# Attention scores in four 32-row strips and four PSUM banks, with the row maximum subtracted on GpSimd

## What was changed

The scores of a tile are written to four PSUM banks instead of three. A product takes 32 rows (two heads) of the query and of the keys, and the key blocks shrink to 154 columns for each of the two halves; each bank holds 2 x 154 columns of scores, and, in banks 0 and 1 behind them, half of the attention output. In bank 2 the logits lie behind the scores. Because the banks are shared, the scores wait for the scaled attention output of the step before (`o_ready`) and for the copied logits, and the product with V waits for the copied scores (`s_out`). ScalarE copies all 1,232 scores of a row to SBUF, VectorE takes the minimum there, GpSimd subtracts, and ScalarE exponentiates all in one instruction. GpSimd normalises both layer norms (a subtraction and a multiplication in one instruction), which were ScalarE's. The loops of the attention stage are written out on TensorE, VectorE, ScalarE and GpSimd.

```diff
-BANKS = ((0, 4), (4, 10), (10, 16))
+ROWS = 32
+RG = P // ROWS
+HR = ROWS // DK
+WIDE = KC * HR * NK
+PV_AT, LG_AT = WIDE, 512 - P
...
-        pv_psum, lg_psum = score_ps[:, 3, 0:H * DV], score_ps[:, 0, 512 - P:]
+        pv_psum, lg_psum = score_ps[:, 0:KC, PV_AT:PV_AT + HH * DV], score_ps[:, KC, LG_AT:]
+        score_out = score_ps[:, :, 0:WIDE].rearrange("p g (c x) -> p g c x", c=KC)
...
+            def normalise(t, u, ln, i, to, done):
+                pool.tensor_scalar(to[:, u, :], xall[:, t, :], ln[1][:, i, 0:1], ln[3][:, i, 0:1], ALU.subtract,
+                                   ALU.mult).then_inc(s[done], 1)
...
+            def subtract_top(t):
+                v = t % 2
+                pool.wait_ge(s["top_done"], t + 1)
+                p = prob[:, v, :].rearrange("p (h k) -> p h k", h=H)
+                pool.tensor_tensor(p, top[:, v, :].rearrange("p (h a) -> p h a", a=1).broadcast_to([P, H, NK]), p,
+                                   ALU.subtract).then_inc(s["p_sub"], 1)
...
-                    dve.wait_ge(s["s_ps"], t + 1)
-                    dve.tensor_reduce(top[:, v, 0:FEW], few, AX.X, ALU.min).then_inc(s["top_done"], 1)
+                    dve.wait_ge(s["s_out"], t + 1)
+                    if t >= 2:
+                        dve.wait_ge(s["p_sub"], t - 1)
+                    dve.tensor_reduce(top[:, v, :], prob[:, v, :].rearrange("p (h k) -> p h k", h=H), AX.X, ALU.min
+                                      ).then_inc(s["top_done"], 1)
...
-                    dve.tensor_reduce(top[:, v, FEW:].rearrange("p (q h) -> p q h", q=2), many, AX.X, ALU.min
-                                      ).then_inc(s["top_done"], 1)
...
-                    dve.tensor_tensor(p, top[:, v, FEW:].rearrange("p (q h a) -> p q h a", q=2, a=1)
-                                      .broadcast_to([P, 2, MANY, NK]), many, ALU.subtract).then_inc(s["s_sub"], 1)
...
+                if there(k, SLAG):
+                    t, v = k - SLAG, (u + SLAG) % 2
+                    act.wait_ge(s["s_ps"], t + 1)
+                    if t >= 2:
+                        act.wait_ge(s["pt_ps"], 3 * (t - 1))
+                    act.activation(prob[:, v, :].rearrange("p (c g x) -> p g c x", c=KC, g=RG), score_out, ACT.Copy
+                                   ).then_inc(s["s_out"], 1)
...
-                    for h in range(FEW):
-                        act.activation(prob[:, v, h * NK:(h + 1) * NK], score_ps[:, 0, h * NK:(h + 1) * NK], ACT.Exp,
-                                       bias=top[:, v, h:h + 1], scale=-1.0).then_inc(s["p_exp"], 1)
...
-                    act.wait_ge(s["s_sub"], t + 1)
-                    act.activation(prob[:, v, FEW * NK:], prob[:, v, FEW * NK:], ACT.Exp).then_inc(s["p_exp"], 1)
...
+                    act.wait_ge(s["p_sub"], t + 1)
+                    act.activation(prob[:, v, :], prob[:, v, :], ACT.Exp).then_inc(s["p_exp"], 1)
...
                     pe.wait_ge(s["q_sb"], t + 1)
-                    if past(t, 1):
-                        pe.wait_ge(s["s_sub"], t)
-                    masked = u % 8 == SLAG
-                    for q in (1, 2, 0):
-                        if q == 0 and past(t, 1):
-                            pe.wait_ge(s["p_exp"], PARTS * t - 1)
...
-                            mm = pe.matmul(score_ps[:, q, (h0 - first) * NK:(h1 - first) * NK], qT[:, v, c, :],
-                                      kblk[:, one(t // 8 * KC + c, 1), (h0 - c * HH) * NK:(h1 - c * HH) * NK],
...
+                    if t >= 1:
+                        pe.wait_ge(s["s_out"], t)
+                    if there(k, DLAG + 1):
+                        pe.wait_ge(s["o_ready"], k - DLAG)
+                    if there(k, GLAG + 1):
+                        pe.wait_ge(s["lg_sb"], k - GLAG)
+                    masked = t % 8 == 0
+                    for c in range(KC):
+                        for g in range(RG):
+                            mm = pe.matmul(score_out[:, g, c, :], qT[ROWS * g:ROWS * (g + 1), v, c, :],
+                                           kblk[ROWS * g:ROWS * (g + 1), t // 8 * KC + c, :], start=(c == 0),
+                                           stop=(not masked and c == KC - 1), skip_group_check=True)
...
                     pe.wait_ge(s["pt_sb"], 3 * t + 2)
+                    if there(k, SLAG):
+                        pe.wait_ge(s["s_out"], k - SLAG + 1)
...
-            for k in range(8):
...
-            with pe.Fori(1, B) as n:
-                for u in range(8):
-                    step(8 * n + u, u)
-            for k in range(NT, NT + GLAG):
+            for k in range(NT + GLAG):
```

More of the change, by code:

```diff
@@ L85 @@
 V_KEPT_CTX = V_VALUES + KC
-V_KEYS = V_KEPT_CTX + HH
+V_KEYS = V_KEPT_CTX + 1 + HR
 V_BLOCKS = V_KEYS + NCH
@@ L93 @@
 A_GATE = 1
-A_KEYS = A_GATE + HH
+A_KEYS = A_GATE + HR
 MERGE_LIM, MERGE_SUM, MERGE_PLACE = 21, 39, 58
@@ L159, in build @@
         wq, wk, wv, wo = (proj[:, i * KC * D:(i + 1) * KC * D].rearrange("p (k n) -> p k n", k=KC) for i in range(4))
-        kblk = sb("kblk", [P, B * KC, FLAT])
+        keyroom = sb("keyroom", [P, 4928])
+        kblk = keyroom[:, 0:B * KC * HR * NK].rearrange("p (a f) -> p a f", a=B * KC)
         vblk = proj[0:CH, 4 * KC * D:].rearrange("p (b q w) -> p b q w", b=B, q=KC * NCH)
@@ L169, in build @@
         head_of = sb("head_of", [P, HH])
-        minus_half = sb("minus_half", [P, 1])
+        odd_even = sb("odd_even", [P, HR])
+        minus_half = sb("minus_half", [P, SETS])
         gate_in = sb("gate_in", [P, 2])
@@ L255, in build @@
         need, avail, eq = small[:, 0, 0:1], small[:, 1, :], small[:, 2, :]
-        free = kblk[0:LP].rearrange("p a f -> p (a f)")
+        free = keyroom[0:LP]
         at = [0]
@@ L380, in _, with rstd @@
             assert made[0] == C_READY
-            def rstd(n, i, ln, ready, mid, done):
+            def rstd(n, i, w, ln, ready, last, mid, done):
                 _, mv, var, to = ln
[L385 to L391, removed]
+                pool.wait_ge(s[ready], last)
+                pool.tensor_scalar(var[:, i:i + w, :], mv[:, i:i + w, 1:2], EPS, None, ALU.add).then_inc(s[mid], 1)
+                pool.wait_ge(s[mid], n + 1)
+                pool.tensor_tensor(to[:, i:i + w, 0:1], var[:, i:i + w, :], minus_half[:, 0:w].rearrange(
+                    "p (w a) -> p w a", a=1), ALU.pow).then_inc(s[done], 1)
@@ L393, in file @@
+            def normalise(t, u, ln, i, to, done):
+                pool.tensor_scalar(to[:, u, :], xall[:, t, :], ln[1][:, i, 0:1], ln[3][:, i, 0:1], ALU.subtract,
+                                   ALU.mult).then_inc(s[done], 1)
             def file(q, v):
                 pool.wait_ge(s["places"], RS * q + RS)
-                pool.tensor_copy(lval_by_step[:, one(q, 1), :], m8[:, v:v + 1].rearrange("p a r w -> p a (r w)")
+                pool.tensor_copy(lval_by_step[:, q:q + 1, :], m8[:, v:v + 1].rearrange("p a r w -> p a (r w)")
@@ L397, in file @@
                                  ).then_inc(s["filed"], 1)
-                pool.tensor_copy(lidx_by_step[:, one(q, 1), :], i8[:, v:v + 1].rearrange("p a r w -> p a (r w)")
+                pool.tensor_copy(lidx_by_step[:, q:q + 1, :], i8[:, v:v + 1].rearrange("p a r w -> p a (r w)")
                                  ).then_inc(s["filed"], 1)
[L401 to L404, removed]
-                if past(k, PICK + 1):
[L406 to L416, removed]
-            for k in range(NT, NT + GLAG):
-                step(k, k % 2)
+            def subtract_top(t):
[4 more added lines that the diff above has]
+                                   ALU.subtract).then_inc(s["p_sub"], 1)
@@ new lines, in step @@
+            def step(k):
+                if k < 8:
+                    rstd(2 * k, k, 1, ln1, "aggr1", SETS * k + 1, "var1", "rstd1")
+                if there(k, GLAG):
+                    t, v = k - GLAG, (k - GLAG) % 2
+                    rstd(t, v, 1, ln2, "aggr2", t + 1, "var2", "rstd2")
+                    if t >= 2:
+                        pool.wait_ge(s["x2T_ps"], t - 1)
+                        pool.wait_ge(x2_stored[v], 8 * (t - v))
+                    pool.wait_ge(s["rstd2"], t + 1)
+                    normalise(t, v, ln2, v, x2, "x2_ready")
+                if there(k, 0):
+                    if k >= 2:
+                        pool.wait_ge(s["xT_ps"], k - 1)
+                    pool.wait_ge(s["rstd1"], 2 * k + 1 if k < 8 else 16)
+                    normalise(k, k % 2, ln1, k, xn, "xn_ready")
+                if k < 8:
+                    rstd(2 * k + 1, 8 + (SETS - 1) * k, SETS - 1, ln1, "aggr1", SETS * k + SETS, "var1", "rstd1")
+                if past(k, PICK + 1):
+                    file(k - PICK - 1, (k - PICK - 1) % 2)
+                if there(k, SLAG):
+                    subtract_top(k - SLAG)
@@ L419, in _ @@
+            for k in range(NT + GLAG):
+                step(k)
             q = NT + GLAG - PICK - 1
@@ L529, in _ @@
             dve.wait_ge(s["consts"], C_HEADS)
```

(92 more changed lines are left out.)

29 lines of the change are left out of this document (3 added, 26 removed).

## The program it belongs to

```python
def reference(x, ctx, mask, g_xattn, g_ffn, Wq, Wk, Wv, Wo, Wr, W1, b1, W2, b2):
    def attention(query, key, value, mask):          # 16 heads of width 16
        Q, K, V = proj(query, Wq), proj(key, Wk), proj(value, Wv)
        scores = jnp.einsum('bhqd,bhkd->bhqk', Q, K) / np.sqrt(16)
        scores = jnp.where(mask[:, None, None, :] == 0, -jnp.inf, scores)
        scores = jnp.where(jnp.triu(jnp.ones((1024, 77), bool), k=1), -jnp.inf, scores)
        out = jnp.einsum('bhqk,bhkd->bhqd', jax.nn.softmax(scores), V)
        return out.transpose(0, 2, 1, 3).reshape(4, 1024, 256) @ Wo

    def experts(x):                                  # 48 experts, 4 slices each
        xf = x.reshape(-1, 256)
        vals, idx = jax.lax.top_k((xf @ Wr.T).T, 128)
        w = jax.nn.softmax(vals, axis=-1)
        h = gelu(jnp.einsum('ecd,esdm->ecsm', xf[idx], W1) + b1[:, None])
        y = jnp.einsum('ecsm,esmk->ecsk', h, W2) + b2[:, None]
        y = y.reshape(48, 128, 256) * w[..., None]
        return jnp.zeros_like(xf).at[idx.reshape(-1)].add(y.reshape(-1, 256)).reshape(x.shape)
    x = x + jnp.tanh(g_xattn[0]) * attention(layernorm(x), ctx, ctx, mask)
    return x + jnp.tanh(g_ffn[0]) * experts(layernorm(x))
```

## Where the time went without the edit

| what | value |
|---|---|
| time, median of 3 runs | 690.11 us (685.38 to 691.1) |
| the profiled execution's own time | 687.16 us |
| its span | 685.4 us |
| PE busy | 577.6 us (84%) |
| DVE busy | 391.5 us (57%) |
| ACT busy | 304.1 us (44%) |
| POOL busy | 260.5 us (38%) |

### Its profile

One profiled execution on the slowest core, in us unless ns is written; L12 is line 12 of the kernel. 1 busy time (PEld: TensorE's weight loads), 2 busy tenths in 40 slices (PEclk: granted clock), 3 DMA queues, 4 the chain that ended last, 5 costly groups with the idle time before them and its releaser, 6 DMA issues. The chain is left out here.

```text
span 685.4 us, 14911 instructions
## 1 busy us (share of the span) xinstructions
PE 577.6 (84%) x4510; PEld 505.2 (74%) x4510; DVE 391.5 (57%) x1284; ACT 304.1 (44%) x879; POOL 260.5 (38%) x440
## 2 busy tenths in 40 slices
PE   5789999999999999985000699998998889899992
PEld 3668888888888888873000599997998878789991
DVE  3657679999999999999997022221222121222221
ACT  0346666666666666662002244442343333334441
POOL 3446621111111111112120755554665555557632
PEclk9689999999999999995555699998999999999997
DMA  8990000200020002000911299999898988963322
GB/s 237 360 356 18 17 17 17 78 17 15 15 77 15 15 15 77 15 17 16 323 54 46 72 295 285 282 276 253 227 289 249 254 228 235 239 166 55 57 31 23
DMA packets 79704, 91.35 MB, mean 133 GB/s; under 512 B 8453, under 2 KB 53158, under 8 KB 79654
## 3 DMA queue, kind: packets, MB, share of 16 engines
q1 hardware_dynamic: 67455, 76.88, 35.3%
q0 software_dynamic: 10752, 12.64, 10.9%
q10 hardware_dynamic: 1447, 1.18, 0.8%
HBM read 75.21 MB, written 15.47 MB: 132 GB/s over the span
## 5 line engine op out<-in xcount | busy, mean ns | idle before, releaser
L965 ACT ACTIVATE probT<-score_ps,b1T 128x128 f32<-128x128 f32 x384 | 109.8, 368 | 191.0 <-PE score_ps L1171 191.0
L1171 PE MATMUL score_ps<-xT,w 128*128 128x128 f32 x1024 | 135.9, 288 | 0.5 <-DVE xT L823 0.5
L1171 PEld LDWEIGHTS score_ps<-xT,w 128*128 128x128 f32 x1024 | 129.6, 202 | 2.3 <-DVE xT L823 0.9
L840 DVE TENSOR_SCALAR x<-bank,meta 128x256 f32<-128x256 f32 x48 | 23.2, 483 | 173.4 <-DMA out_dram<-x,meta 152.1
L459 POOL DMA_INDIRECT out_dram<-x,meta x48 | 77.6, 1616 | 102.8 <-DVE x L840 72.8
L1060 PE MATMUL score_ps<-kblk,qT 128*128 (+3 forms) x256 | 80.0, 452 | 1.9 <-DVE prob L630 1.3
L386 POOL TENSOR_SCALAR ln_var<-ln_mv 128x1 f32<-128x1 f32 x64 | 14.1, 221 | 173.4 <-DVE ln_mv L681 146.5
L1106 PE MATMUL score_ps<-proj,probT 124*128 (+4 forms) x640 | 74.3, 273 | 0.0
L1106 PEld LDWEIGHTS score_ps<-proj,probT 124*128 124x128 f32 (+1 forms) x640 | 74.0, 192 | 0.1
L1060 PEld LDWEIGHTS score_ps<-kblk,qT 128*128 128x128 f32 x256 | 44.5, 197 | 25.7 <-issue 18.8
L441 POOL DMA_INDIRECT meta<-table,slot_of x48 | 47.4, 988 | 32.5 <-DMA table<-prob 18.1
(11 more groups left out here) (180 smaller groups left out, 983.2 us busy)
## 6 DMA issues: line engine op xcount, KB each, us to landing
w<-in_L_ffn_W_dram SPq DMA_DIRECT2D x160, 256.0 KB, 4.3
xall<-in_L_ffn_W_dram SPq DMA_DIRECT2D x60, 256.0 KB, 4.1
proj<-in_L_ffn_W_dram SPq DMA_DIRECT2D x20, 256.0 KB
xall<-in_x_dram SPq DMA_DIRECT2D x8, 512.0 KB, 10.4
normed<-x SPq DMA_DIRECT2D x32, 128.0 KB, 1.7
out_dram<-xall SPq DMA_DIRECT2D x8, 512.0 KB, 3.4
table<-prob ACTq DMA_DIRECT2D x2, 384.0 KB, 4.9
meta<-table,slot_of POOLq DMA_INDIRECT x48, 4.1
```

The costliest lines, as they stand in the source:

```text
L965: act.activation(hT[:, e % 2, m, :], h_psum[e % 2][:, m, :], ACT.Gelu, bias=b1T[:].rearrange("p n c -> p (n c)")[:, NM * e + m:NM * e + m + 1]
L1171: mm = pe.matmul(h_psum[e % 2][:, m, :], w1[e % W][:, sl, k, c::2], xgT[:, e % 2, k, :], start=(k == 0), stop=(k == KC - 1))
```

## On the chip

Run time went up by 8.7%.

The changed kernel takes 747.54 us (median of 4 runs, 742.11 to 751.54) against 687.75 us of the kernel before (median of 4, 683.36 to 691.1): ratio 1.0868, 95% interval 1.0762 to 1.0974. It is 60 us slower. The profiled execution has a span of 748.3 us, against 685.4.

What follows compares the result with a forecast made beforehand. The prediction took TensorE and VectorE to bound the kernel at once, with a new ring through the scaled attention output. It summed 690 + 11 (24 picking steps) - 4 (earlier steps, shorter key blocks) = 697 us, range 679 to 714.

Steps and rivals of the forecast that it cites:

- the ring that it put the loss in: Attention steps: scores wait for VectorE's scaled output of the step before, behind row minimum and ScalarE's copy; 9.0 us a step.
- GpSimd gets the subtraction and has room: Attention stage: GpSimd can take the row-maximum subtraction, which takes 1.11 us off VectorE.
- Eight earlier steps and the shorter key blocks give back about 4 us: Eight steps without picks, and the shorter key blocks, save about 4 us of the kernel's time.
- One step is 9.0 us against 8.53: Steps that pick top values: 6.15 + 1.4 + 1.25 + 0.2 us each, adding 11 us over 24 steps.
- The scores at 1.4 us: TensorE's eight score products: 1.4 us taken, between 1.86 with weight loads one after another and about 0.6 together.
- The prediction's strongest case for a faster kernel: TensorE's four strips really run together: a step is 8.2 us and the kernel takes 678 us.
- ScalarE's copy: ScalarE copies 1,232 scores in an estimated 1.25 us, from 924 in 0.97, and stays under its share.
- hand-overs: Hand-overs in each attention step that picks, put at 0.2 us a step.
- one reduction of 1,232 elements: VectorE's reductions of 308 and 924 elements, about 1.55 us, become one of about 1.4 us.
- from the start of the row minimum to the scaled output: VectorE's stretch in a step: 7.09 us before, 6.1 to 6.2 without the subtraction and with a dependence bare.
- GpSimd's instructions are slow: Rival from the experiments, no chance given: GpSimd's slow instructions, with the lower clock, make the cost, not their order.
- The lower clock: Rival from the experiments, no chance given: the lower granted clock, with GpSimd's slow instructions, makes the cost.

## Looking back

### Why the prediction was wrong

The main cause of the slowdown is the place of the subtraction in GpSimd's list. GpSimd works through its list in order. In the changed kernel the subtraction of the row maximum comes last in each step, behind an instruction that waits for VectorE's work of the same step: in the ramp (the first eight steps, while the pipeline fills) the reciprocal roots for three later tiles, whose layer-norm statistics VectorE makes at the end of the step, and in the later steps the filing of values that VectorE picks after the row minimum. The exponential waits for the subtraction, the copy of the router logits stands behind the exponential on ScalarE, and the next step's scores wait for that copy. The logits shared a bank with the scores before too, but then only the last score products waited for the copy, and now the first does. With the subtraction moved ahead of both, and nothing else changed, the kernel took 694.6 us instead of 747.5, which gives back 52.9 us; measured against the kernel before of each series, the loss fell from 59.8 to 8.75 us. Moving it in the ramp steps alone gave 714.6 us. The prediction was 697 us, with a range of 679 to 714; it had the direction and about an eighth of the size (7 us against 60). The direction was in the main luck: the ring that it put the loss in is not the one that made it. In the kernel with the subtraction first on GpSimd and the logits copied before the exponential, where that ring alone holds the late steps, the time was 689.5 us, 0.8% above the kernel before.

- "GpSimd gets the subtraction and has room." This step failed. The room was there in busy time: GpSimd was busy for 14.69 of 30 us in the worst stretch, 60 to 90 us. It wasn't there in the order of its list: in one ramp step it idled 9.11 us in front of work that stands before the subtraction, which began 8.87 us after the row minimum was ready. The prediction looked at the load of the engine and not at what waits ahead of the instruction.
- "Eight earlier steps and the shorter key blocks give back about 4 us." They cost 35: the start, in which the key blocks are made, was 5.0 us shorter, but six ramp steps went from 7.8 to 14.5 us each, 40.4 us in all. The prediction looked only at the ring through the scaled output, in the steps that pick, where it is longest; the ramp steps have another, which passes through the end of the step.
- "One step is 9.0 us against 8.53." The late steps, those with picks, are 9.63 against 8.65. The priced ring (scores, copy, row minimum, picks, scaled output, next scores) exists, but it is not the one that held the changed kernel: in 12 of 14 late steps the scores waited for the copied logits. With the logits copied before the exponential the priced ring was bare: 8.75 us a step, the scores waiting for the scaled output in all nine steps looked at, and 8.72 with the subtraction first as well. Scaling the output earlier on top of both moves cut the step to 8.49 us and the kernel to 681.7, 0.8% below the kernel before (interval 0.3% to 1.2%). So it was a true ring, ranked wrongly.
- The scores at 1.4 us, between "one after another" (1.86) and "together" (0.6), were 0.81 us for sixteen instructions against 2.34 before. The strips run together: before, the same 1,232 columns went through in four products, one after another. The Trainium skill, page "TensorE: Matmul & The Clock Gate", section "Measured speedup vs the span model", gives 3.07 times for four row strips of 32 with 512 columns; this trace has 2.34 / 0.81 = 2.9 against products of all 128 rows, weight loads included. So the trace is close to it. The prediction's strongest case for a faster kernel, 678 us with steps of 8.2, had this right and failed all the same, as it too rested on the free ride through GpSimd. The ring itself, when bare, measured 8.61 us: 0.81, ScalarE's copy 1.20, 6.26 to the scaled output, and 0.34 for hand-overs where 0.2 was said.
- The other terms held: one reduction of 1,232 elements took 1.44 us (1.4 said), ScalarE's copy 1.20 (1.25 said), and from the start of the row minimum to the scaled output it was 6.27 us in the kernel with the subtraction first (6.15 said).

Two rivals fell. GpSimd's instructions are slow, but the same instructions in another order gave 52.9 us back, and with the subtraction back on VectorE the kernel still took 724.2 us: the ramp healed, and the late steps went to 9.99 us. The lower clock is a consequence in the main: the granted clock was 0.72 and 0.70 from 60 to 120 us, after idle times of TensorE of 6 to 7 us in each step, and from 100 to 105 us, right after one of these, it was 0.50, which is 1.2 GHz; with the subtraction earlier in the ramp steps alone it was 0.89 and 1.00. It made the ramp worse: in one such step the scores took 1.41 us instead of 0.81, the first turning of the probabilities 1.92 instead of 1.04 and the query projection 1.92 instead of 1.16, 2.2 us together. At that rate five such steps hold about 11 of the 40 us that the ramp lost. That is an estimate from the rows; no run held the clock apart.

What stays open is which part of the change is worth what when freed: no run took back the four-bank layout, the written-out loops or the layer norms on GpSimd alone, and none let the products outside the logits' bank start before the copy, as they did before. The early steps never came back to the 7.8 us of the kernel before (8.5 to 9.1 in the kernels of the experiments where the ramp healed), and in the kernel with the subtraction first GpSimd's chain of two reciprocal roots, two normalisations and the subtraction is still seen ahead of the exponential there. GpSimd was busy for 23.53 of 30 us from 60 to 90 us in that kernel, so in the ramp its load may be the next limit; no run shows it.

### What to carry to other kernels

Before moving work to an idle engine, read what stands ahead of it in that engine's list and what each of those waits for; an engine with half its time free can be the one that sets the step. When buffers are joined in one bank, write down every new wait and follow it once round until it comes back to itself, in the ramp steps as well as in the steady ones, and price each ring: here there were three, of about 15 us (in the ramp, through the end of the step), 9.7 (through the filing on GpSimd and the copied logits) and 8.6 (through the scaled output). A wait that was harmless behind the first products can set the step once it stands ahead of them. When an experiment removes one ring and the gain stops short, look which wait is named now, since two gains that close at the same instruction don't add.

### What the runs showed of the hardware

GpSimd's normalisation of a 128x256 tile, one input from SBUF and two column scalars, takes 1.22 us; ScalarE's took 0.59 to 0.64 in the kernel before. Its subtraction of 1,232 elements takes 2.25 us, while the same instruction on VectorE takes 1.43. The Trainium skill, page "GPSIMD Engine Reference", section "4.1 Engine selection", puts two-input operations at about twice VectorE's time and one-input ones at roughly line rate; this case has 1.57 times for the first. For the second no run has the same instruction on both engines; GpSimd's normalisation took about twice ScalarE's.

VectorE's subtraction, both of whose inputs lie in SBUF, holds up GpSimd instructions that begin while it runs. The timelines of GpSimd and of VectorE in the kernel with the subtraction back on VectorE:

```profile
244.85 1.22 POOL L396 TENSOR_SCALAR xn<-xall,ln_mv,ln_rstd 128x256 f32<-128x256 f32 x1
...
247.81 0.21 POOL L402 COPY lval<-m 112x32 f32<-112x32 f32 x1 [1.74 <-DVE i L611]
...
255.86 1.49 POOL L402 COPY lval<-m 112x32 f32<-112x32 f32 x1
```

```profile
245.58 1.43 DVE L646 TENSOR_TENSOR prob<-top,prob 128x1232 f32<-128x1232 f32 x1
...
255.86 1.43 DVE L646 TENSOR_TENSOR prob<-top,prob 128x1232 f32<-128x1232 f32 x1
```

The copy that begins with VectorE's subtraction takes 1.49 us instead of 0.21, about as long as the subtraction. In this trace all nine GpSimd instructions that began during such a subtraction took 1.0 to 1.3 us longer than usual. One that was already under way, like the normalisation at 244.85, took its usual 1.22. The same page, section "1. Specifications", says that GpSimd's way to SBUF is shared with VectorE and contended by VectorE instructions with two SBUF inputs; the trace agrees.
